# Seven value products of a wide attention moved into the head of an earlier, 8-wide attention

**Profiler page.** How to read it: one execution, slowest core, us unless ns; L and a number is a source line. 1 busy time by engine, 2 the same in 40 slices (tenths; PEclk the granted TensorE clock), 3 DMA queues, 4 the chain that set the end, 5 groups by cost and what they waited for, 6 DMA issues and landing times.

```text
span 585.1 us, 13032 instructions
## 1 busy us (share of the span) xinstructions
PE 528.8 (90%) x4785; PEld 301.1 (51%) x4793; DVE 441.8 (76%) x1246; ACT 341.3 (58%) x679; POOL 217.6 (37%) x214
## 2 busy tenths in 40 slices
PE   8899999998898899988987799679999999999896
PEld 4345666657743233333334477334665566954464
DVE  6989999996457789737874899847777776597563
ACT  4588888888324265645652868247777778522212
POOL 2047777777300000000003348104878788500100
PEclk9989999999979799999996989978999999999998
DMA  9670000001300000000000220000000000000000
GB/s 243 128 217 3 2 2 2 3 1 39 132 13 1 1 1 2 2 1 2 1 19 31 60 81 29 2 1 1 1 2 2 1 3 2 2 0 2 0 1 19
DMA packets 24082, 15.40 MB, mean 26 GB/s; under 512 B 8083, under 2 KB 22230, under 8 KB 23894
## 3 DMA queue, kind: packets, MB, share of 16 engines
q1 hardware_dynamic: 24022, 14.60, 9.3%
HBM read 14.33 MB, written 0.26 MB: 25 GB/s over the span
## 4 chain that ended last, share of the span: by engine, by line
PE 50%; issue 22%; DVE 14%; POOL 7%; ACT 7%; DVEq 0%; POOLq 0%; ACTq 0%
PE pspair L490 7%; PE psM L440 6%; PE psS L464 4%; PE psO L508 4%; PE pspair L910 3%; PE pspair L677 2%; PE psO L702 2%; PE pspair L407 2%; PE pspair L464 2%; PE psS L407 2%; ACT PP L1211 2%; POOL PP L2245 2%; POOL PP L2242 1%; DVE Oall L1823 1%; PE psS L898 1%
## 5 line engine op out<-in xcount | busy, mean ns | idle before, releaser
L2233 POOL TENSOR_TENSOR ln_rs<-ln_ve,minus_half 128x4 f32<-128x4 f32 x10 | 10.2, 1024 | 212.0 <-DVE ln_ve L1448 208.8
L490 PE MATMUL pspair<-ident,PP 128*128 128x128 f32 x528 | 85.1, 284 | 3.8 <-ACT PP L1211 3.1
L490 PEld LDWEIGHTS pspair<-ident,PP 128*128 128x128 f32 x528 | 56.4, 142 | 32.1 <-issue 18.6
L1574 DVE TENSOR_TENSOR PP<-pspair,PP 128x512 f16<-128x512 f32 x68 | 46.8, 688 | 31.1 <-ACT PP L1195 31.1
L508 PE MATMUL psO<-V,PP 128*128 128x64 f16 x1536 | 65.7, 193 | 2.2 <-DVE Oall L1609 2.0
L508 PEld LDWEIGHTS psO<-V,PP 128*128 128x128 f16 x1536 | 61.5, 98 | 5.9 <-DVE PP L1574 2.8
L1276 ACT ACTIVATE PP<-pspair 128x1024 f32<-128x1024 f32 x48 | 46.5, 1021 | 28.7 <-PE pspair L688 28.7
L2242 POOL TENSOR_TENSOR PP<-acc,one 128x512 f16<-128x512 f32 x32 | 33.3, 1042 | 72.9 <-ACT acc L1193 72.9
L1211 ACT ACTIVATE PP<-scores_m,nm 128x512 f32<-128x512 f32 x68 | 49.4, 727 | 7.8 <-DVE nm L1548 4.6
L2242 POOL TENSOR_TENSOR PP<-y_sb,one 128x512 f16<-128x512 f32 x32 | 33.3, 1041 | 19.8 <-ACT y_sb L1193 19.8
L1195 ACT CAST PP<-pspair 128x512 f16<-128x512 f32 x68 | 39.5, 581 | 1.2 <-PE pspair L490 1.2
(11 more groups left out here) (504 smaller groups left out, 1227.0 us busy)
## 6 DMA issues: line engine op xcount, KB each, us to landing
W<-in_L_ffn_W SPq DMA_DIRECT2D x16, 256.0 KB, 2.8
bigw<-in_L_xattn_w_q SPq DMA_DIRECT2D x2, 512.0 KB, 6.9
bigw<-in_L_xattn_w_kv SPq DMA_DIRECT2D x1, 1024.0 KB, 4.8
V<-in_ctx SPq DMA_DIRECT2D x1, 512.0 KB, 3.9
bigw<-in_L_xattn_w_v SPq DMA_DIRECT2D x1, 512.0 KB, 5.2
mask_b<-in_mask_BxS_ff SPq DMA_DIRECT2D x1, 512.0 KB, 6.9
bigw<-in_L_xattn_w_k SPq DMA_DIRECT2D x1, 512.0 KB, 6.0
bigw<-in_L_xattn_w_o SPq DMA_DIRECT2D x1, 512.0 KB, 4.2
```

The source lines that it names most:

```text
L490: mm = pe.transpose(bank[f"T{j % 2}"][:, k * P:(k + 1) * P], Pb[j % 4][:, k * P:(k + 1) * P], ident[:])
L1574: dve.tensor_tensor(PTL[j % 4][:, 0:a.keys], ps[:, 0:a.keys], PTH[j % 4][:, 0:a.keys], ALU.subtract).then_inc(free[f"T{j % 2}"], 1)
```

**Old kernel.**

- median of 3 runs: 583.85 us
- profiled execution: time, span: 586.79 us, 585.1 us
- TensorE (PE) busy, weight loads (PEld): 528.8 us (90%), 301.1 us (51%)
- VectorE (DVE) busy: 441.8 us (76%)
- ScalarE (ACT) busy: 341.3 us (58%)
- GpSimd (POOL) busy: 217.6 us (37%)

**Reference program.**

```python
x = x + _L1_xattn_ref(_layernorm(x), ctx_1024, ctx_1024, mask, ...)   # 16 heads, 8 wide: the "8-wide context attention"
x = x + _L1_ffn_ref(x, ...)      # self-attention 8 wide, then a mixture of 8 experts, each with its layer norm
x = x + _L2_xattn_ref(_layernorm(x), ctx_1024, ...)                   # 16 heads, 64 wide: the "second wide attention"

def _L2_xattn_ref(x, context, ln_gamma, ln_beta, w_q, w_kv, w_out, b_out, gate):
    xn = _layernorm(x, ln_gamma, ln_beta)
    q = xn @ w_q
    k, v = split(context @ w_kv)          # v: 1024 tokens x 1024, does not depend on x
    attn = softmax(q * 64 ** -0.5 @ k.T)  # per head
    return (attn @ v) @ w_out + b_out, times tanh(gate)
```

**Patch.** V2 to V8 are made in L1x's head, in places where TensorE ran filler matmuls: three around the layer norm and the query, one behind the first repeated query, and one in each of the three rounds of natural tiles that lead. For these seven, ScalarE copies the product in f32 into one of four buffers, and POOL makes both halves (multiply by one into f16, then subtract). V9 to V12 follow L1x, and V13 to V15 the mixture of experts. The wait for banks S3, T0, T1 and O moves from before the leading rounds to round 0. The angles of the chosen tokens move on VectorE from ahead of L1x's query to the end of L1x; their copy out of PSUM stays.

```diff
+        FILL = (2, 3, 4, 5, 6, 7, 8)
+        V32 = [t[:, k * 512:(k + 1) * 512] for t in (ctxTm, maskf) for k in range(2)]
...
+        def pe_fill_value(pe, n, b):
+            c, half = n // 2, n % 2
+            pe_one(pe, f"L2.V{n}", b, ctxT[:, c * P:(c + 1) * P], bigw[:, 2, half * 512:(half + 1) * 512])
...
# pe_packed, natural()
-                if nr < a.lead:
-                    pe.matmul(pairs[0][:, 0, :], ident16[:], ident16[:].unsqueeze(1).broadcast_to([P, 4, P]),
-                              start=True, stop=True)
+                if nr < a.lead and a.mask and part == 0:
+                    pe_fill_value(pe, 6 + nr, ("S3", "T0", "T1")[nr])
+                elif nr < a.lead:
+                    for _ in range(2 if a.mask else 1):
+                        pe.matmul(pairs[0][:, 0, :], ident16[:], ident16[:].unsqueeze(1).broadcast_to([P, 4, P]),
+                                  start=True, stop=True)
...
# pe_packed, before and in the rounds
-            spare(pe, "S0", 3)
-            for b in ("S2", "S3", "T0", "T1", "O"):
-                if fills[b]:
-                    pe.wait_ge(free[b], fills[b])
+            if a.mask:
+                pe_fill_value(pe, 5, "T1")
+            spare(pe, "S0", 1 if a.mask else 3)
+            pe.wait_ge(free["S2"], fills["S2"])
             for r in range(-a.lead, a.rounds + 2):
+                if r == 0:
+                    for b in ("S3", "T0", "T1", "O"):
+                        if fills[b]:
+                            pe.wait_ge(free[b], fills[b])
...
# pe_l1x
             pe_wide_values(pe, "L2", range(0, 2), "T0 T1")
-            spare(pe, "S0", 3)
+            pe_fill_value(pe, 2, "S3")
             pe_ln(pe, "L1x", XN[0])
-            spare(pe, "S0", 2)
+            pe_fill_value(pe, 3, "S1")
             emptied(pe, "L1x.xt")
             pe_one(pe, "L1x.q", "M", sqT[:, 0, :], XT[0][:])
-            spare(pe, "S0", 5)
+            pe_fill_value(pe, 4, "T0")
+            spare(pe, "S0", 2)
             pe_packed(pe, L1X, ["L1x.v0", "L1x.v1"])
             pe_out(pe, L1X, lambda c: sqT[:, 3, :], 1)
-            pe_wide_values(pe, "L2", range(2, 6))
+            pe_wide_values(pe, "L2", range(9, 13))
...
# pe_l2x
-            pe_wide_values(pe, "L2", range(6, 2 * NC))
+            pe_wide_values(pe, "L2", range(13, 2 * NC))
+            pe.wait_ge(sem("L2.vsplit"), len(FILL))
...
# ScalarE: called behind V0 and V1, L1x's transposes, its query, the first repeated query, and in each leading round
+        def act_fill_value(act, n):
+            k = FILL.index(n)
+            ps = filled(act, f"L2.V{n}")
+            if k >= len(V32):
+                act.wait_ge(sem("L2.vsplit"), k - len(V32) + 1)
+            nc.scalar.copy(V32[k % len(V32)], ps[:]).then_inc(free_of(f"L2.V{n}"), 1)
...
# VectorE, l1x()
-                l3_angles()
+                copy("L3f.pos", pos_p[:], NT)
                 low("L1x.q", q16[:, TOK:2 * TOK], q16[:, 0:TOK], scale=float(DN) ** -0.5)
-                packed(L1X)
+                packed(L1X, [l3_angles])
...
# VectorE, l2x(): low halves behind the layer norm
-                        lows("L2", range(7, 8)), twice_normed=True)
-                for step in lows("L2", range(8, 16)):
+                        lows("L2", range(14, 15)), twice_normed=True)
+                for step in lows("L2", range(15, 16)):
...
# POOL, between rstd("L1x") and rstd("L1f")
+            for k, n in enumerate(FILL):
+                half = slice(n % 2 * 512, (n % 2 + 1) * 512)
+                emptied(pool, f"L2.V{n}")
+                pool.tensor_tensor(VH[:, n // 2, half], V32[k % len(V32)], one[:].broadcast_to([P, 512]), ALU.mult)\
+                    .then_inc(sem("L2.vhigh"), 1)
+                pool.wait_ge(sem("L2.vhigh"), k + 1)
+                pool.tensor_tensor(VL[:, n // 2, half], V32[k % len(V32)], VH[:, n // 2, half], ALU.subtract)\
+                    .then_inc(sem("L2.vsplit"), 1)
```

More of the change, by code:

```diff
@@ L1278, in act_packed @@
             repeated_q(0)
+            if a.mask:
+                act_fill_value(act, 5)
             for c in range(halves):
@@ L1281, in act_packed @@
             for r in range(-a.lead, a.rounds + 2):
+                if a.mask and r < 0:
+                    act_fill_value(act, 6 + r + a.lead)
                 if 0 <= r < a.rounds:
@@ L1366, in _ @@
             act_wide_values(act, "L2", range(0, 2))
+            act_fill_value(act, 2)
             act_copy(act, "L1x.xt", XT[0][:])
+            act_fill_value(act, 3)
             act_high(act, "L1x.q", q16[:, 0:TOK], scale=float(DN) ** -0.5)
+            act_fill_value(act, 4)
             act_packed(act, L1X)
             act_out(act, L1X, 1)
-            act_wide_values(act, "L2", range(2, 6))
+            act_wide_values(act, "L2", range(9, 13))
             act.wait_ge(sem("L3f.angle"), 1)
@@ L1382, in _ @@
             act_moe(act)
-            act_wide_values(act, "L2", range(6, 2 * NC))
+            act_wide_values(act, "L2", range(13, 2 * NC))
+            act.wait_ge(sem("L2.vsplit"), len(FILL))
             nc.scalar.activation(warm[:], one[:], ACT.Exp)
@@ L1834, in l1f @@
             def l1f():
-                ln("L1f", X, XN[1], lows("L2", range(2, 3)))
-                for step in lows("L2", range(3, 6)):
+                ln("L1f", X, XN[1], lows("L2", range(9, 10)))
+                for step in lows("L2", range(10, 13)):
                     step()
@@ L1913, in l1f @@
                 dve.wait_ge(sem("L1g.added"), 2)
-                ln_gain("L1gn", acc, "L1_ffn_ln2_g", lambda t: X[:, t, :], X, "L1gn.xn", lows("L2", range(6, 7)))
+                ln_gain("L1gn", acc, "L1_ffn_ln2_g", lambda t: X[:, t, :], X, "L1gn.xn", lows("L2", range(13, 14)))
                 dve.wait_ge(sem("L1gn.xn"), NT)
@@ L2048, in l3_angles @@
             def l3_angles():
-                copy("L3f.pos", pos_p[:], NT)
                 emptied(dve, "L3f.pos")
```

**Effect.** The kernel now needs 1.3% less time.

The changed kernel takes 578.71 us (median of 11 runs, 574.79 to 581.43), the kernel before 585.41 us in 11 runs beside it: 6.7 us or 1.1% less by the medians. The estimated ratio, which need not be that of the medians, is 0.9868 (95% interval 0.9845 to 0.9892), 1.3% faster. A ratio leaves out executions more than 1.5% above the fastest of the same kernel, of which there were three: two of the version with fillers in the later head, its first profile among them, and one of the version with six fillers. The profiled execution of the changed kernel has a span of 578.0 us (585.1 before).

What follows compares the result with a forecast made beforehand. The prediction took the chain to be bound by value products waiting for banks that VectorE empties between norm steps, then the table load and keys. Terms -8.4 + 1 + 0.5 = -6.9 us gave 577 us, range 573 to 581.

Steps and rivals of the forecast that it cites:

- -8.4 us in the head of the second wide attention: Second wide attention's head, behind the experts: with three products left, not ten, the query product starts 8.4 us earlier.
- +1 us for a lower clock there: Second wide attention's head: TensorE idles more under the norms, so the clock is perhaps lower; 1 us back.
- +0.5 us in the head of the 8-wide attention: 8-wide attention's head: seven products replace filler matmuls during VectorE's maxima, with little slack; 0.5 us lost.
- the end of the new chain: Second wide attention's head: low half, four additions to 380.24 us, then 1.5 us; query product near 381.7 us.
- the 3.41 us on the tile psS: Second wide attention's head, kernel before: four value products alone were said to hold the chain for 3.41 us.
- products at a slow clock would hold up VectorE's maxima: 8-wide attention's head: slow fills delay every opening round, eating the gain, 588 us; slower by over 1%: chance 0.06.
- denser work might hold the clock up: 8-wide attention's head: counterweight to the feared delay at granted clock 0.82; no separate size, net 0.5 us lost.
- The angles: 8-wide attention: on VectorE they end before its query half could start, and later meet idle time; no term.

Runs made afterwards that it cites:

- the version with fillers in the later head: Changed kernel plus 27 filler matmuls in the head of the second wide attention: 575.92 us, ratio 0.9820; run again, 576.17 us, ratio 0.9818.
- the version with six fillers: Version with five products moved, with 6 filler matmuls instead of 16 ahead of the second wide attention's transposes: 575.83 us, ratio 0.9829.

**Why the prediction was right.**

The forecast was 577 us from 583.85, by three terms: -8.4 us in the head of the second wide attention, +1 us for a lower clock there, +0.5 us in the head of the 8-wide attention. Measured: 578.71 us beside 585.41, so -6.7 us where -6.9 was forecast. In the two profiled executions the first two terms come to -8.74 and +1.26 us, the third to -0.14. That the total agrees so closely is partly luck: stages of which the forecast says nothing moved by -0.90, +2.42 and -0.98 us and nearly cancel.

**The main cause: seven value products no longer stand between the experts and the second wide attention's query, and the remaining three run under the layer norms.** From the start of the norm behind the experts to the query product the kernel before took 18.42 us, the changed one 9.68: -8.74 us. The forecast read the end of the new chain off the old one: the low half that VectorE ended at 379.10 us, the norm's four additions of 1.14 us, then 1.5 us for transposes and copy. The changed trace has just that order, with 2.42 us from the start of those additions to the query product (2.64 forecast), and the table load (1.28 us) and the keys done 2.7 us before the additions begin. With the seven products left out and nothing put in their place anywhere, the kernel took 579.65 us, ratio 0.9889 (0.9853 to 0.9925), against 0.9868 (0.9845 to 0.9892) for the change, and the same stretch 9.69 us: within the intervals the gain lies here. One row was misread, which changes nothing in the sum: the 3.41 us on the tile psS are four matmul records, so two products and not four.

**What made the products dear was where the wait for banks put them.** The timeline of the kernel before, then its chain of waits:

```profile
374.93 1.13 PE L407 MATMUL pspair<-bigw,ctxT 128*128 128x512 f32 x2 [0.90 <-DVE V L1491]
...
379.14 2.07 PE L407 MATMUL pspair<-bigw,ctxT 128*128 128x512 f32 x2 [3.09 <-DVE V L1491]
```

```profile
379.14 2.07 PE pspair L407 x2
381.22 3.41 PE psS L407 x4
384.63 1.81 PE pspair L407 x4
```

Four of the ten products find empty PSUM banks. The fifth waits 0.90 us and the sixth 3.09 us until VectorE has written a low half, and VectorE does that between its norm steps. So the sixth starts only at 379.14 us, when the second norm is nearly over, and from there the last five products stand in the chain one behind the other with their own time, 7.29 us, and the evacuation of the last, the table load and the keys behind them. With five products left there, not three, none waits for the second norm, and the stretch was as short (9.55 us, 578.72 us in time). An equal share for each of the seven products would have given 12.2 us. No version kept all ten and freed the banks sooner, so what the wait costs by itself is read from the trace and not tested. The table load behind the last product was a link too: moved ahead of the ten products, it shortened the stretch by about 1 us in the one trace that was taken (17.38 us, 18.28 to 18.54 in three with the load behind). The Trainium skill (ScalarE: Activation LUTs, What ACT_TABLE_LOAD costs) gives about 1.283 us for the load itself, and the traces agree with 1.28. The drain of about 1.38 us that the page adds does not show here: in the kernel before, ScalarE's instruction ahead of the load ended 0.01 us before it and the next one began 0.02 us behind it (387.07 and 388.38 us, the load from 387.08 to 388.36).

**The lower clock had the right sign; its size depends on the execution of before that it is compared with.** The query product went from 1.10 to 2.05 us. From it to POOL's first halving (f16 high half) in the attention the changed kernel needs 11.9 us. That is 1.3 more than the profiled execution of before, which itself opened the attention partly at the low clock, as one other trace with ten products there did (10.7 us each, with a first projection of 2.08 us), but 2.9 more than the other three (9.1 us, first projection 1.1). With 27 filler matmuls put around the query of the changed kernel, the granted clock over 380 to 388 us rose from 0.50 to 1.00, and norm to first halving shrank from 21.61 to 18.63 us. So the term was 1.3 to 2.9 us where 1 was forecast, and 3 us of the stretch can be had back; in time the version with fillers took 576.17 us beside 578.98, with intervals that overlap. The Trainium skill (TensorE: Matmul & The Clock Gate, What's actually happening) says that the slow state is the default and that activity releases it, with 1.2 and 2.4 GHz as the two levels; these traces agree, 0.50 with idle TensorE under the norms and 1.00 with fillers in the same place.

**The head of the 8-wide attention was sized wrong: 0.5 us lost was forecast, nothing was lost.** The forecast feared that products at a slow clock would hold up VectorE's maxima, and allowed that denser work might hold the clock up. The second held: with the seven products in that head (the fills) the granted clock over 184 to 199 us was 1.00 in every trace, with one plain filler matmul per half round of the opening score tiles 0.70 to 0.84, with two plain ones 1.00 again. The attention, from its first score tile to its last output copy, took 62.4 us in all six traces that had the seven fills, 62.3 to 65.5 (64.0 in the mean) in the five traces with one plain filler, and 61.5 us with two. So the f32 products cost 0.9 us against plain fillers that hold the clock, and against the kernel before, at 62.5 us, nothing.

**That clock gain does not reach the end as a whole, and this part is open.** From the attention's end to the experts' first split the changed kernel took 66.6 us in one profile and 67.3 in another, the kernel before 64.2. In the first of these profiles the granted clock over 252 to 262 us was 0.83, in the kernel before 1.00. But traces with the same fills also show 64.0 to 65.6 us, and one without them 67.3. Over both stretches the five traces with one plain filler take 129.0 us in the mean (126.6 to 129.6), the six with seven fills 128.1 (126.4 to 129.7). With the fills in place and ten products kept behind the experts the kernel took 583.85 us, ratio 0.9970 (0.9934 to 1.0006): a small gain or none. Where the clock falls next seems to vary from execution to execution.

**The angles were rightly given no term.** Moved alone, the time was 585.90 us, ratio 1.0011 (0.9984 to 1.0037).

**The lowest time** came from moving five products, filling the places of the other two with cheap matmuls, and putting fillers around the wide attention's query: 574.90 us, ratio 0.9789 (0.9750 to 0.9829) beside 0.9835 (0.9791 to 0.9879) for the change. The medians are 4 us apart; the intervals overlap a little. The same version with 6 fillers in place of 16 ahead of the query had a shorter head, but 575.83 us and a ratio of 0.9829.

**What to carry to other kernels.**

To price work that stands in a chain, ask how many pieces find an empty buffer and which engine's later work frees the next one: here four of ten cost nothing, a fifth nearly nothing, and the five behind them all of it. Independent work moved into an earlier stage can take the place of filler matmuls, if another engine is idle to take it away (here the stage kept its length, 62.4 us against 62.5). When a stretch loses its work, look at the granted clock of what follows: the new idle time may want fillers, but only as many as end before the next real instruction is ready (16 delayed it by 1.5 us, 6 did not).

**What was not expected of the hardware.**

- A TensorE that counts as fully busy is not one at full clock: over 380 to 388 us of the kernel before it was busy for 8.00 of 8 us at a granted clock of 0.71, behind a wait of 3.09 us for a bank. One product took 2.07 us at the start of that work, two together 1.81 us at its end.

```profile
380.00:388.00 8.00, 8.00 (x15) 3.18 (x14) 5.39 (x9) 3.90 (x6) 0.00 (x0) 0.71 0.00 0
```

- Over 9 us from the first score tile of the 8-wide attention, at nearly equal busy time of TensorE (8.27 and 8.15 us), the granted clock was 1.00 with two filler matmuls per half round of score tiles and 0.64 with one.
- Executions of one program differ by their clock: the kernel before ran from 583.61 us (mean granted clock 0.971) to 590.41 us (0.949) in one series, as much as the whole gain of the change. Stage lengths from traces told more than these times: from the query product to POOL's first halving, for example, seven traces at full clock took 9.07 or 9.08 us.
